# Four rows of an image column in adjacent partitions: the input tiles of three convolution stages

### Which function is being tuned?

```python
def _L0_conv_ref(x, ...):                       # x: 16 x 192 x 56 x 56, float32
    y = jnp.einsum('bchw,oc->bohw', x, pw_w)
    x_pw = bn(y, pw_g, pw_b, pw_m, pw_v) + x
    out = bn(dwconv(x_pw, dwk_w), ...)          # depthwise, 13x13
    out = out + bn(x_pw * dw1_w.reshape(1, -1, 1, 1), ...)
    return jax.nn.gelu(out, approximate=False)

def _omni(x, a, w1, w3, w5):                    # depthwise 1x1, 3x3, 5x5 in one
    return a[0] * x + a[1] * _dw(x, w1) + a[2] * _dw(x, w3) + a[3] * _dw(x, w5)

def _block(x, ...):
    xs = _ln(tok, ln1_g, ln1_b)
    xi = _omni(xs, att_alpha, att_w1, att_w3, att_w5)
    ...                                         # linear attention over xi; tok = tok + its result
    xf = _ln(tok, ln2_g, ln2_b)
    xi = _omni(xf, ffn_alpha, ffn_w1, ffn_w3, ffn_w5)
    ...                                         # feed-forward over xi; tok = tok + its result
```

### What does the change do?

A pixel of row `a` and column `col` of the input tile now stands in partition `4 * col + a`, for both kernel sizes. Before, it stood in `6 * col + a` for 5x5, with two partitions in six left empty, and in `9 * (col // 2) + 2 * a + col % 2` for 13x13, with one in nine left empty. The contraction runs over 104 partitions in place of 116 (13x13), and over 78 in place of 114 (5x5); the selection matrices that place the taps follow. The 13x13 loads are four of 26 partitions instead of eight of 13, and the semaphore counts follow.

```diff
 def load_windows(eng, tile, plane, k, first, count, signal, rows=range(4)):
     kw = band(k)[0]
     for a in rows:
         ahead = (a < TR // 2) == plane.turned
-        for x in range(SIDE[k]):
-            at = SIDE[k] * a + x
-            eng.dma_start(tile[at:at + PITCH[k] * (kw // SIDE[k] - 1) + 1:PITCH[k]].rearrange("p s h b c i -> p s (h b c i)"),
-                          dram(plane.t, plane.at(x - k // 2, (a + 2) % TR, 0, first) + (1 if ahead else 0),
-                               [[SIDE[k] * plane.col, kw // SIDE[k]], [TW * plane.col, NT], [1, plane.B * count * SL]])
-                          ).then_inc(signal, 16)
+        eng.dma_start(tile[a:a + TR * (kw - 1) + 1:TR].rearrange("p s h b c i -> p s (h b c i)"),
+                      dram(plane.t, plane.at(-(k // 2), (a + 2) % TR, 0, first) + (1 if ahead else 0),
+                           [[plane.col, kw], [TW * plane.col, NT], [1, plane.B * count * SL]])
+                      ).then_inc(signal, 16)
...
-SIDE = {5: 1, 13: 2}
-PITCH = {5: 6, 13: 9}
-LOADS = {5: 16 * TR, 13: 16 * TR * 2}
+LOADS = 16 * TR
...
-ROWS5 = PITCH[5] * band(5)[0]
+ROWS5 = TR * band(5)[0]
...
-ROWS = {13: 116, 5: ROWS5 + 2 * EDGES}
+ROWS = {13: TR * band(13)[0], 5: ROWS5 + 2 * EDGES}
...
-                select13[:, K13 * a + d, w, PITCH[13] * (col // 2) + 2 * a + col % 2] = 1
+                select13[:, K13 * a + d, w, TR * col + a] = 1
...
-                select5[:, 2 * (K5 * a + d), w, PITCH[5] * col + a] = 1
+                select5[:, 2 * (K5 * a + d), w, TR * col + a] = 1
```

More of the change, by code:

```diff
@@ L771, in _ @@
             sp.wait_ge(sums_stored, 16)
-            sp.wait_ge(norm_loaded, AHEAD * (LOADS[5] + 16))
+            sp.wait_ge(norm_loaded, AHEAD * (LOADS + 16))
             for u in range(OUTS):
@@ L780, in _ @@
                 if g:
-                    pe.wait_ge(loaded[g % WINDOWS], LOADS[13] * (g // WINDOWS + (g % WINDOWS > 0)))
+                    pe.wait_ge(loaded[g % WINDOWS], LOADS * (g // WINDOWS + (g % WINDOWS > 0)))
                 if g:
@@ L798, in _ @@
                     if unit == 0:
-                        pe.wait_ge(over.loaded, LOADS[13])
+                        pe.wait_ge(over.loaded, LOADS)
                     if unit >= NB:
@@ L1047, in _ @@
             dve.memset(sums[:].rearrange("p s h b c i -> p (s h b c i)"), 0.0).then_inc(step, 1)
-            dve.wait_ge(sums_loaded, LOADS[5])
+            dve.wait_ge(sums_loaded, LOADS)
             s1, s2 = [sums[:, :, 0, :, n].rearrange("p s b i -> p (s b) i") for n in range(2)]
@@ L1072, in _ @@
                     there = g % WINDOWS < ahead
-                    dve.wait_ge(in_loaded[g % WINDOWS], LOADS[5] * (g // WINDOWS + 1 - there) + 16 * (not there))
+                    dve.wait_ge(in_loaded[g % WINDOWS], LOADS * (g // WINDOWS + 1 - there) + 16 * (not there))
                 for n in range(PARTS):
```

### What does the profiler show before the change?

One profiled execution on the slowest core, in us unless ns is written; L12 is line 12 of the kernel. 1 busy time (PEld: TensorE's weight loads), 2 busy tenths in 40 slices (PEclk: granted clock), 3 DMA queues, 4 the chain that ended last, 5 costly groups with the idle time before them and its releaser, 6 DMA issues. The chain is left out here.

```text
span 876.9 us, 14115 instructions; the slowest of 8 cores (864.4 to 876.9 us)
## 1 busy us (share of the span) xinstructions
PE 664.7 (76%) x5312; PEld 521.6 (59%) x5312; DVE 564.1 (64%) x757; ACT 512.0 (58%) x1086; POOL 325.1 (37%) x305
## 2 busy tenths in 40 slices
PE   4987989946964966963834582379649999999997
PEld 3976868835852531311413581168538888888886
DVE  3365445459960687999999961379915555555554
ACT  2654545544522686887886984646336465564653
POOL 5420000000000577898897600800315354353443
PEclk9997989977996987996985897579969999999999
DMA  8968853424769030070000037676799200100101
GB/s 189 301 164 222 252 191 121 154 85 128 248 179 199 17 84 1 1 128 0 1 0 0 1 73 174 189 197 226 220 203 213 60 19 16 32 16 17 33 16 32
DMA packets 60861, 96.50 MB, mean 110 GB/s; under 512 B 8184, under 2 KB 44073, under 8 KB 60553
## 3 DMA queue, kind: packets, MB, share of 16 engines
q1 hardware_dynamic: 55883, 88.71, 37.6%
q0 software_dynamic: 1248, 3.65, 1.6%
q10 hardware_dynamic: 3662, 3.24, 1.3%
HBM read 60.36 MB, written 35.22 MB: 109 GB/s over the span
## 5 line engine op out<-in xcount | busy, mean ns | idle before, releaser
L1990 POOL TENSOR_TENSOR hidden_part<-hidden_whole,hidden_part 128x448 fp32r<-128x448 f32 x84 | 94.0, 1153 | 136.3 <-ACT hidden_part L1969 136.2
L274 PE MATMUL omni_ps<-conv_windows,conv_bands 114*56 114x112 f32 x1536 | 83.8, 267 | 31.2 <-DVE conv_windows L1081 29.9
L274 PEld LDWEIGHTS omni_ps<-conv_windows,conv_bands 114*56 114x56 f32 x1536 | 77.0, 133 | 40.4 <-issue 25.5
L1879 PE MATMUL f_out_ps<-hidden_part,ffn_wv_parts 128*128 128x448 f32 (+1 forms) x420 | 90.7, 370 | 0.7 <-POOL hidden_part L1990 0.7
L274 PEld LDWEIGHTS dw_ps<-conv_windows,conv_bands 116*56 116x56 f32 x1536 | 75.3, 133 | 10.1 <-ACT conv_out L890 7.5
L274 PE MATMUL dw_ps<-conv_windows,conv_bands 116*56 116x112 f32 (+1 forms) x1536 | 80.6, 264 | 0.7 <-DMA conv_windows<-x_pointwise 0.7
L1879 PEld LDWEIGHTS f_out_ps<-hidden_part,ffn_wv_parts 128*128 128x128 f32 (+1 forms) x420 | 72.3, 177 | 14.2 <-POOL hidden_part L1990 5.7
L2025 DVE TENSOR_SCALAR hidden_whole<-f_hid_ps 128x448 f32<-128x448 f32 x84 | 52.2, 622 | 32.1 <-POOL hidden_part L1990 19.3
L1136 ACT ACTIVATE conv_out<-omni_ps 120x224 f32<-120x224 f32 x96 | 29.3, 378 | 64.1 <-PE omni_ps L274 45.3
L1420 PE MATMUL proj_ps<-mixT_low,kvr_weights_low 128*128 128x448 f32 x84 | 42.7, 592 | 28.3 <-ACT k_all L1484 27.0
L1033 POOL MEMSET omni_zero<- 128x1 f32 x2 | 0.2, 98 | 172.1 <-POOLq L708 130.9
(11 more groups left out here) (208 smaller groups left out, 1596.4 us busy)
## 6 DMA issues: line engine op xcount, KB each, us to landing
conv_windows<-x_pointwise SPq DMA_DIRECT2D x44, 208.0 KB
conv_windows<-y_gelu SPq DMA_DIRECT2D x28, 288.0 KB
conv_windows<-tok SPq DMA_DIRECT2D x24, 288.0 KB
ffn_tok<-tok SPq DMA_DIRECT2D x4, 1344.0 KB, 21.1
y_gelu<-conv_out SPq DMA_DIRECT2D x11, 448.0 KB
att_mix<-conv_out SPq DMA_DIRECT2D x11, 448.0 KB
ffn_mix<-conv_out SPq DMA_DIRECT2D x11, 448.0 KB
mix_low_and_ends<-att_mix SPq DMA_DIRECT2D x16, 224.0 KB, 5.9
```

The lines of the kernel that those rows point to most:

```text
L274: mm = pe.matmul(bank[half * HALF:half * HALF + TP, :, :, lo:hi], bands[0:ROWS[k], at:at + TP], windows[0:ROWS[k], :, half * SETS + q // S ...
L1879: return pe.matmul(bank, rounded(w), rounded(x), start=start, stop=stop)
L1990: pool.tensor_tensor(rounded(kk[n % 2][1][:, h, :]), whole[h % KW], kk[n % 2][0][:, h, :], ALU.subtract).then_inc(kl_ready, 1)
```

### What were the times without the change?

| | |
|---|---|
| time, median of 3 runs | 876.57 us |
| the profiled execution's own time, and its span | 878.67 us, 876.9 us |
| the cores' spans | 864.4 to 876.9 us |
| busy: TensorE, VectorE, ScalarE, GpSimd | 664.7, 564.1, 512.0, 325.1 us |
| DMA over the span | 96.50 MB, 110 GB/s |
| 13x13 matmuls | from 75.3 to 182.3 us |
| first 5x5 stage, VectorE on the tiles | 200.3 to 253 us |
| second 5x5 stage, VectorE on the tiles | 568.0 to 628.0 us |

### What was expected?

The prediction took transfers to set part of the pace where the change acts, with compute unchanged. It summed 3.8 + 4 + 3.6 - 1.4, about 10 us, to 886 us, range 872 to 904.

### Faster or slower?

The kernel now needs 4.6% more time.

| | before | after |
|---|---|---|
| median | 876.09 us (4 runs) | 915.56 us (4 runs, 911.36 to 921.5) |
| ratio | | 1.0459, 95% interval 1.0386 to 1.0532 |
| the cores' spans, profiled execution | 864.4 to 876.9 us | 865.6 to 913.8 us |
| the cores' mean granted TensorE clock | 0.887 to 0.896 | 0.826 to 0.868 |

The kernel became 4.6% slower. In a few executions one die runs slower than the other; the ratios leave these out, and where a run has no ratio its lowest time is compared.

What follows compares the result with a forecast made beforehand.

Steps and rivals of the forecast that it cites:

- no compute term changes: Whole kernel: the same bytes and unchanged column counts leave every compute term as it was.
- Loads into a narrower target lengthen by 15%: 13x13 and 5x5 loads: DMA engines meeting at the same on-chip places lengthen loads 15%, a guess, bounds zero and a third.
- 3.8 us in the chain: Second 5x5 stage, load of the third group: 15% on its 25.14 us in the chain that ended last.
- 4 us in the later loads of the last 5x5 stage: Second 5x5 stage: another 4 us over the three remaining loads, which have little slack.
- 3.6 us in the 13x13 stage: 13x13 stage: lengthening on the 24 us window with share 0.85, passed on by the waiting store.
- Half of the 13x13 issues saved: 13x13 stage: gives back at most 1.4 us before the first matmul and part of 4.2 us TensorE waited for ScalarE.
- The strongest way to a slower result: 13x13 and 5x5 loads: a loss of a third more than doubles three terms to about 25 us, giving 900 us.

### Why was the prediction wrong?

It said 886 us with a range of 872 to 904; the kernel took 915.56 us.

The main cause: with the 5x5 contraction shortened from 114 to 78 partitions, TensorE stayed at 1.2 GHz (a granted clock of 0.50) through most of the two 5x5 stages of the slowest core, and took 16.3 us for a group of 32 channels where VectorE had set a pace of about 9.1 us. What shows it: with the change left as it is and only zero rows added to the contraction, to 96 partitions, the time over that of the kernel before is 0.9982 (0.9952 to 1.0012); with the loads and partitions of the kernel before and the contraction cut to 78, which leaves out part of the input columns and the mask, the lowest of five times is 912.85 us, against 874.65 us for the kernel before.

- *The same bytes are moved and no operation's column count changes, so no compute term changes.* This is the step that failed. The column counts did stay the same, and at the higher clock a matmul over 78 partitions has the same median of 258 ns as one over 114. But the clock it runs at was taken as given. Over the whole profiled execution of the slowest core the 5x5 matmuls went from 267 to 365 ns on average. On core 6, compared before and after, 32 us were lost between the 13x13 convolution and the attention, and 10 us more before the feed-forward.
- *Loads into a narrower target lengthen by 15%: 3.8 us in the chain, 4 us in the later loads of the last 5x5 stage, 3.6 us in the 13x13 stage.* Nothing of the three terms is left in the time: with the new loads kept and the contraction padded to 96 partitions it is that of before, and in the chain of waits that ended last the load of the third group takes 23.38 us where it took 25.14. The 4 us had no row behind them, and the 3.6 us left out the share of 0.85 that stands beside them; with it they are 3.1. One load did come later: TensorE waited 3.7 to 7.0 us for the first 13x13 load on every core of the four profiled kernels with four loads a tile, and 0.7 to 2.8 us on every core of the two with eight. Whether the narrower target or the halved number of loads does that was not tried; the last 13x13 matmul started no later for it, from 176.0 to 180.1 us on the cores of the changed kernel, before from 174.6 to 182.6. For the 5x5 loads, the Trainium skill, page SBUF — State Buffer, section Door 1: The DMA port swizzle, has the bandwidth of a DMA depend on how many of 16 ports its partitions reach; by its table, as an estimate, a row's 18 partitions reach 10 ports four apart and 14 six apart. No run here shows a cost of that.
- *Half of the 13x13 issues saved give back at most 1.4 us of waiting for the first 13x13 load, and part of the 4.2 us that TensorE lost as ScalarE waited for a store.* The size fits, the way only in part, so some of it is luck. With the 13x13 half of the change alone the kernel took 876.36 us, 0.997 of the kernel before in the same runs (0.9944 to 0.9995). The first wait was not given back: it grew on every core, from between 0.7 and 2.6 us to between 3.8 and 6.5. ScalarE's wait for the store became shorter on seven of eight cores, 2.1 us at most where it was 1.3 to 5.6; on the eighth it was 4.8 us, before 4.3.
- *The strongest way to a slower result is a loss of a third in the loads, 900 us.* The direction came true by a way that was not among those named. In the changed kernel the DMA engines were less busy in the second 5x5 stage than before, 0.46 in place of 0.76 of the time from 600 to 632 us. VectorE's waits for loads there, 14.0 us on the slowest core, followed from the slow matmuls, since a load is issued only when the group before it in the same tile has been convolved: with the old loads and the contraction cut to 78 they were 13.0 us.

The rows of the kernel before could have raised the question, though not settled it. From 600 to 632 us, in the second 5x5 stage, TensorE was busy for 27.04 us at a clock of 1.00, beside VectorE's 31.97, which set the pace. At half the clock TensorE had to become the slower of the two.

### What carries over to other kernels?

Here a matmul over 78 partitions took the same 258 ns as one over 114 at the same clock, so unused rows look like waste; when they are removed, look at the granted clock of that stage in a profile of the changed kernel, on every core. Where the clock has dropped, try padding the contraction with zero rows: here 18 of them brought 78 partitions to 96 and gave back the whole 4.6%, with no other change. A group of matmuls whose mean grew (267 to 365 ns) with the same columns and count, while the other large groups kept theirs, pointed at the engine's clock here, and so did cores that disagree within one execution (865.6 to 913.8 us).

### What did the runs show of the hardware?

- A TensorE that is busy for 10.00 of 10 us, window after window, ran at a granted clock of 0.50 with matmuls over 78 partitions; in the kernel before, the same stage on the same core had 6.56 us of 10 busy at its end and a clock of 1.00, with matmuls over 114. The two levels, 0.50 and 1.00, are those of the Trainium skill, page TensorE: Matmul & The Clock Gate, Part 1, section What's actually happening, and the trace agrees with it there. The same section has the rate set by how busy TensorE has been; of the busy time of the profile that does not hold here, and the measurement decides.
- Rows that hold zeros in the weights helped as rows that hold taps did: with 18 or 34 of them added to 78 the median of the 5x5 matmuls was 258 ns on all eight cores.
- The same program went either way. On core 1 of the changed kernel the clock was 1.00 up to 230 us, 0.91 in the next 10 us, of which TensorE was busy for 8.09, and then 0.50 with 10.00 of 10 us busy. In the execution with 78 partitions and the old loads, core 6 had a median of 258 ns and ended at 872.7 us, core 5 of the same die 391 ns and 911.0 us. What decides between them, and what happens between 78 and 96 partitions, was not tried and stays open.
- In the 13x13 stage the change shortened the contraction from 116 to 104 partitions, and the clock stayed: 263 ns a matmul, against 264 before.
